# Second-pass weights read straight from fp32 by GpSimd's converting queue, in place of bf16 copies made in DRAM

## The edit

The four bf16 tensors in DRAM and the ten conversions of tiles 2 to 11 are gone. GpSimd issues ten loads of 1024 KB (bf16) directly from the fp32 inputs into SBUF: four for `WO` in tile 14, after the statistic of slot 3; two for `WKK` and two for `WR` after slot 7; two for `WF` in tile 15 after slot 5. SyncE no longer loads them. The waits on TensorE and VectorE name the last piece of each weight.

```diff
 # SyncE
                 if i == LAST:
                     s.wait_ge(*at("pd", LAST - 1, 1, 3))
                     load_gated(1)
-                    s.wait_ge(*at("pq", LAST, 3))
-                    s.wait_ge(*at("cv", 5))
-                    s.dma_start(out=WKK[:, :], in_=wkbf_d[:, :]).then_inc(*landed("wk", 0))
-                    s.wait_ge(*at("cv", 7))
-                    s.dma_start(out=WR[:, :], in_=wrbf_d[:, :]).then_inc(*landed("wr", 0))
                 store_gated(*parts[0])
                 store_gated(*parts[1])
-                if i == NT - 2:
-                    s.wait_ge(*at("pv", i + 1, 1, 3))
-                    for n in range(4):
-                        s.wait_ge(*at("cv", n))
-                    for n in range(2):
-                        s.dma_start(out=WO[:, n * 8192:(n + 1) * 8192],
-                                    in_=wobf_d[:, n * 8192:(n + 1) * 8192]).then_inc(*landed("wo", n))
...
-                    s.wait_ge(*at("pg", LAST, 1, 1))
-                    s.wait_ge(*at("cv", 9))
-                    s.dma_start(out=WF[:, :], in_=wfbf_d[:, :]).then_inc(*landed("wf", 0))
 # GpSimd, in the loop over tiles i and slots n, after gate_stat(i, c, h)
-                    if n == 3 and 2 <= i <= 11:
-                        if i >= 3:
-                            g.wait_ge(*at("cv", i - 3))
-                        g.dma_start(out=conv[i - 2][0], in_=conv[i - 2][1]).then_inc(*landed("cv", i - 2))
+                    if (i, n) == (LAST - 1, 3):
+                        g.wait_ge(*at("pv", LAST, 1, 3))
+                        for k in range(4):
+                            g.dma_start(out=WO[:, k * 4096:(k + 1) * 4096],
+                                        in_=wo_d[:, k * 4096:(k + 1) * 4096]).then_inc(*landed("wo", k))
+                    if (i, n) == (LAST - 1, 7):
+                        g.wait_ge(*at("pq", LAST, 3))
+                        for k in range(2):
+                            g.dma_start(out=WKK[:, k * 4096:(k + 1) * 4096],
+                                        in_=wkk_d[:, k * 4096:(k + 1) * 4096]).then_inc(*landed("wk", k))
+                        for k in range(2):
+                            g.dma_start(out=WR[:, k * 4096:(k + 1) * 4096],
+                                        in_=wr_d[:, k * 4096:(k + 1) * 4096]).then_inc(*landed("wr", k))
+                    if (i, n) == (LAST, 5):
+                        g.wait_ge(*at("pg", LAST, 1, 1))
+                        for k in range(2):
+                            g.dma_start(out=WF[:, k * 4096:(k + 1) * 4096],
+                                        in_=wf_d[:, k * 4096:(k + 1) * 4096]).then_inc(*landed("wf", k))
 # VectorE, scale_wo (TensorE's waits on wk, wr and wf change in the same way)
-                    v.wait_ge(*at("wo", 1))
+                    v.wait_ge(*at("wo", 3))
```

More of the change, by code:

```diff
@@ L108, in build @@
     cols_d = dt("cols", [128, 32], F32, kind="ExternalInput")
[L109 to L112, removed]
     og_d = dt("og", [L, 2048], BF16)
@@ L450, in _ @@
             g.wait_ge(*at("cst", 0))
[L451 to L454, removed]
             for i in range(NT):
@@ L780, in k_product @@
                 if j == 0:
-                    t.wait_ge(*at("wk", 0))
+                    t.wait_ge(*at("wk", 1))
                 t.wait_ge(*at("vxk", j, 7))
@@ L794, in r_product @@
                 if j == 0:
-                    t.wait_ge(*at("wr", 0))
+                    t.wait_ge(*at("wr", 1))
                 t.wait_ge(*at("vxr", j, 7))
@@ L807, in f_product @@
                 if j == 0:
-                    t.wait_ge(*at("wf", 0))
+                    t.wait_ge(*at("wf", 1))
                 t.wait_ge(*at("vh", j, 1))
```

## The computation

```python
# gated linear attention, 4 heads, key width 256, value width 512 per head
q = heads(x @ Wq) * dk**-0.5;  k = heads(x @ Wk);  v = heads(x @ Wv)
gk = logsigmoid(x @ gk_w1 @ gk_w2 + gk_b2) / 16
S_t = S_{t-1} * exp(gk_t) + k_t v_t^T          # recurrence over the 4096 tokens
o_t = q_t S_t
o = rmsnorm(o) * g_norm_w * silu(x @ Wg)
x = layernorm(x + o @ Wo)
# feed-forward with a shift by one token (x_prev)
xr = mu_r*x + (1-mu_r)*x_prev;  xk = mu_k*x + (1-mu_k)*x_prev
x = layernorm(x + sigmoid(xr @ W_r) * (relu(xk @ W_k)**2 @ W_v))
```

## Baseline

| what | value |
| --- | --- |
| median of 3 runs | 1454.36 us (1454.19 to 1454.52) |
| the profiled execution's own time | 1454.93 us |
| its span, slowest core (all cores: 1450.3 to 1453.4) | 1453.4 us |
| granted TensorE clock by core | 0.989 to 0.991 |
| PE busy | 1407.1 us, 97% of the span |
| DVE / ACT / POOL busy | 873.6 / 616.3 / 238.7 us |
| share of PE in the chain that ended last | 94% |
| queue of SyncE (hardware): moved, share of 16 DMA engines | 93.90 MB, 27.8% |
| queue of GpSimd (software): moved, share of 16 DMA engines | 31.98 MB, 14.3% |

### Profiler output for the unedited kernel

How to read it: one execution, slowest core, us unless ns; L and a number is a source line. 1 busy time by engine, 2 the same in 40 slices (tenths; PEclk the granted TensorE clock), 3 DMA queues, 4 the chain that set the end, 5 groups by cost and what they waited for, 6 DMA issues and landing times.

```text
span 1453.4 us, 25789 instructions; the slowest of 8 cores (1450.3 to 1453.4 us)
## 1 busy us (share of the span) xinstructions
PE 1407.1 (97%) x8320; PEld 790.9 (54%) x8320; DVE 873.6 (60%) x1428; ACT 616.3 (42%) x977; POOL 238.7 (16%) x659
## 2 busy tenths in 40 slices
PE   4999999999999999999999989999999999999995
PEld 1664565565565565565556554555555555555553
DVE  1466676676666666667667673655555555555554
ACT  1536446446445455554644613323333333333332
POOL 3011111111111111111111112122222222222212
PEclk8999999999999999999999999999999999999998
DMA  9971142243234134144112197255564545444411
GB/s 140 168 135 37 30 81 52 50 75 69 49 66 71 40 66 81 30 66 81 37 30 52 52 242 211 69 116 118 113 127 114 119 102 106 106 102 102 102 44 58
DMA packets 158279, 127.52 MB, mean 88 GB/s; under 512 B 135235, under 2 KB 135619, under 8 KB 154822
## 3 DMA queue, kind: packets, MB, share of 16 engines
q1 hardware_dynamic: 151670, 93.90, 27.8%
q0 software_dynamic: 6480, 31.98, 14.3%
HBM read 91.25 MB, written 44.04 MB: 93 GB/s over the span
## 4 chain that ended last, share of the span: by engine, by line
PE 94%; DMA 2%; issue 1%; DVE 1%; POOL 1%; ACT 1%; DVEq 0%; POOLq 0%; ACTq 0%
PE PS L522 29%; PE PS L542 15%; PE PS L606 15%; PE PS L788 8%; PE PS L801 8%; PE PS L814 7%; PE PS L582 4%; PE PS L596 4%; PE PS L576 2%; DMA WV<-wv 2%; PE PS L512 1%; PE PS L564 1%; PE PS L497 0%; DVE SB L1129 0%; DVE WO L1145 0%
## 5 line engine op out<-in xcount | busy, mean ns | idle before, releaser
L1120 DVE SCALAR_TENSOR_TENSOR U<-U,EAC,PS 128x512 f32<-128x512 f32 x240 | 168.7, 744 | 129.0 <-PE PS L596 128.9
L522 PE MATMUL PS<-WG,XB 128*128 128x512 bf16 x1024 | 241.7, 379 | 0.0
L522 PE MATMUL PS<-WV,XB 128*128 128x512 bf16 x992 | 230.6, 383 | 8.0 <-DMA WV<-wv 6.6
L606 PE MATMUL PS<-WO,OT 128*128 128x512 bf16 x1024 | 227.0, 382 | 4.2 <-DVE WO L1145 4.2
L606 PEld LDWEIGHTS PS<-WO,OT 128*128 128x128 bf16 x1024 | 100.4, 98 | 126.0 <-issue 6.7
L522 PEld LDWEIGHTS PS<-WG,XB 128*128 128x128 bf16 x1024 | 99.1, 98 | 120.1 <-issue 3.0
L522 PEld LDWEIGHTS PS<-WV,XB 128*128 128x128 bf16 x992 | 96.8, 99 | 123.0 <-issue 15.7
L884 ACT ACTIVATE OG<-PS 128x512 bf16<-128x512 f32 x128 | 76.4, 597 | 174.5 <-PE PS L582 167.6
L403 POOL TENSOR_SCALAR MSQ<-SSQ 128x1 f32<-128x1 f32 x128 | 25.1, 196 | 754.5 <-ACT OG L884 754.4
L874 ACT ACTIVATE GR<-PS 128x512 bf16<-128x512 f32 x128 | 76.3, 597 | 139.6 <-PE PS L522 135.0
L1137 DVE SCALAR_TENSOR_TENSOR OG<-PS,RSD,GR 128x512 bf16<-128x512 f32 x128 | 96.1, 751 | 60.9 <-POOL RSD L406 58.6
(11 more groups left out here) (106 smaller groups left out, 1592.4 us busy)
## 6 DMA issues: line engine op xcount, KB each, us to landing
og<-OG SPq DMA_DIRECT2D x64, 256.0 KB, 2.4
XY<-x SPq DMA_DIRECT2D x16, 1024.0 KB, 5.9
out<-XY SPq DMA_DIRECT2D x31, 512.0 KB, 3.6
XB<-xt POOLq DMA_DIRECT2D x16, 512.0 KB, 6.0
WG<-wg POOLq DMA_DIRECT2D x4, 1024.0 KB, 72.3
wobf<-wo POOLq DMA_DIRECT2D x4, 1024.0 KB, 10.8
WO<-wobf SPq DMA_DIRECT2D x2, 2048.0 KB, 12.2
WV<-wv POOLq DMA_DIRECT2D x3, 1024.0 KB, 28.5
```

Source lines behind the costliest of these rows:

```text
L522: mm = t.matmul(bank(b), XB[i % 3][:, k * 256 + c * 128:k * 256 + c * 128 + 128], W[:, g * 4096 + k * 512:g * 4096 + (k + 1) * 512], start ...
L606: mm = t.matmul(PS[:, b * 512 + n * 512:b * 512 + (n + 1) * 512], OT[j % 2][:, k * 256 + c * 128:k * 256 + c * 128 + 128], WO[:, n * 8192 ...
L1120: v.scalar_tensor_tensor(us, us, EAC[pi % 3][:, m * 2 + pc:m * 2 + pc + 1], bank(DB[e]), ALU.mult, ALU.add).then_inc(*did("vst", i, c, h, e))
```

## A guess before measuring

The prediction took TensorE, 97% busy, to bound the kernel. It added one wait of 33 us at the seam to 1454.4 us, giving 1487 us, with a range of 1464 to 1500.

## Measured

The kernel now needs 4.4% more time.

The changed kernel takes 1529.18 us (median of five runs; 1507.09 to 1647.6), the kernel before 1454.36 us. Runs in which the cores of one die were held back at a lower clock are left out of every ratio here, which leaves 1507.09, 1516.41 and 1529.18 us of the changed kernel. The ratio is 1.0435 (95% interval 1.0356 to 1.0514): slower. The run of 1529.18 us is the profiled one. There the cores spread from 1482.5 to 1527.6 us (before: 1450.3 to 1453.4), and the slowest sets the time.

A forecast was written before the change was run, and what follows sets the result against it.

The forecast's parts named there:

- the conversions in the first pass gave nothing back when removed: First pass: the ten conversions ran under a TensorE 97% busy without being waited for, so removing them gains nothing.
- the wait would be for OT: Seam of the passes: OT of tile 0, issued after the key transposes near 861 us, lands only near 890.
- WO itself would cost about 8 us: Seam: WO lands about 860 us with transposes in between, then scalings and a gate take some 5 us; about 8 alone.
- TensorE waits from 857 to about 890: 33 us: Seam, first product on WO: TensorE, in order, waits for OT of tile 0, landing near 890 us; 33 us.
- a steady 170 GB/s: Converting queue at the seam: the rate it wrote at the start with the DMA engines almost to itself.
- WKK, WR and WF then land before their use: After the seam's wait: these three weights land before their use; no further time was added for them.
- The rival to the other side: Seam: transposes get their share, WO lands by 855 us, tile 15's gaps absorb the stall; 1453 us, chance of faster 0.04.

## Review

### Why the prediction was wrong

The main cause of the outcome: converting loads of fp32 on GpSimd's queue, at the seam of the passes, hold back the transposing loads on SyncE's queue for as long as they last. The DMA engines serve the two queues packet by packet (624 to 625 packets in 23 us on core 2), and a packet is 8 KB on one and 256 bytes on the other. TensorE waited 42.0 us for the transposed `og` (OT) on the slowest core. It was shown from both sides: with eight converting transfers that nobody reads beside the unchanged kernel, the time went from 1454.8 to 1528.3 us in the one run, and that wait came up at 46.5 us; with the same loads on the same queue at the same places, but from bf16 copies, the profiled run took 1456.61 us and the first product on WO started at 857.06 us, as before. The turns by packets alone are not enough for the harm: with the bf16 copies they went 262 to 262 in 6 us, 0.34 us for a packet of GpSimd's queue instead of 0.58, and WO had landed by 847 us instead of 860 (core 2 of the change).

Point by point:

- That the conversions in the first pass gave nothing back when removed held: from 200 to 700 us the DMA engines of the kernel before were busy 0.26 to 0.45 of the time, and PE over 98%. With WO put back and the six other conversions gone, the first product on WO came at 857.43 us (857.34 before). The change moved fewer bytes (117.03 MB against 127.52 MB by DMA) and was slower; the bytes went from where the engines had room to where they had none.
- That the wait would be for OT, and that WO itself would cost about 8 us, held: VectorE waited 8.6 us for WO on the slowest core (8.3 to 10.8 us on seven cores, 15.8 on core 7), and TensorE 42.0 us for OT. With WKK and WR issued later the wait for OT was 6.4 us.
- The step that failed is the term "TensorE waits from 857 to about 890: 33 us". It took the converting queue as drained at 880 to 890 us by a steady 170 GB/s. On cores 2 and 4 it came out so: first WO products at 886.36 and 885.66 us, 28 to 29 us late, spans of 1482.5 and 1485.4 us. Core 1, shifted by a low clock ahead of the seam, took as long as these from issuing WO to that product, 57.1 us (58.4 and 57.8 on cores 2 and 4; 27.3 before). On the five others this took 71.4 to 81.5 us, and the time is that of the slowest core. On core 5 WR landed 48.6 us after its issue, at 902 us, and the first product started at 906.62 us, 49.3 us late: the term was short by 16 us there. On the slowest core the way from WO's issue to that product took 48.2 us longer than before, where 33 were forecast.
- Where the 33 us nearly came out, the path was not the forecast one, and that is luck. The key transposes were to land near 861 us, 27.7 us after their issue, and OT to crawl from there until the queue drains. On core 2 the key transposes took 37.4 us to land (median of four), SyncE came to OT only at 877.36 us, and OT landed in 8.5 us, as without a neighbour.
- What made the five cores later is seen in the busy time of 870 to 880 us, on core 2 and then core 5; the last three columns are the granted clock, the DMA share and GB/s.

```profile
870.00:880.00 10.00, 0.00 (x0) 0.00 (x0) 0.00 (x0) 0.00 (x0) 0.00 (x0) 0.50 1.04 195
```

```profile
870.00:880.00 10.00, 0.00 (x0) 0.00 (x0) 0.00 (x0) 0.00 (x0) 0.00 (x0) 0.50 0.33 55
```

  Both cores wait, but core 2 moves 195 GB/s and core 5 moves 55. From 855 to 878 us core 5 moved 42 GB/s with both queues at work, 104 converting packets to 1235 of the transposes: not packet for packet. In the packet records 15 converting packets of this stretch took 12.7 to 17.1 us each, where most took 0.62; there are 16 DMA engines. Cores 0 and 3 have 15 such packets of 8 to 18 us each and core 6 has 13; cores 1, 2 and 4 have none, and neither have the profiled runs of the four other kernels that were tried. On core 7 it looked like this between 885 and 900 us, by queue:

```profile
q1 hardware_dynamic: 509, 0.12, 142.7%
q0 software_dynamic: 31, 0.22, 7.2%
```

  The 31 converting packets took 7.2% of the time of 16 engines: about what one engine carries. The transposes' packets took 0.67 us each on average meanwhile (142.7% of 16 engines' time over 509), and 0.02 us from 903 to 908 us, when all but the last converting packets were through. It looks as if everything goes at the pace of one engine that still has converting packets to serve; no run tests this. Why an engine falls behind on some cores and not on others was not tried, and stays open.
- "WKK, WR and WF then land before their use" held for the weights but missed what they do on the way. The load of WF fell beside the transposes of y, and 6.1 us were lost behind the first WO product on core 5 and 6.5 us on core 0. Of these, 3.6 and 4.0 us are the wait of the first product on WKK for what VectorE makes of those transposes; the rest goes with a lower granted clock, 0.91 instead of 1.00 in the 20 us around that wait. With WO alone put back, this kind of loss was nearly all that was left: 1466.67 us, with a wait of 8.1 us at that product.
- The profiled run has 19.5 us more that the prediction could not hold: a clock of 0.80 to 0.82 on two cores between 40 and 200 us, ahead of the change's place. It is in the median. The slowest of the six other cores took 1513.9 us. The two other runs, at 1507.09 and 1516.41 us, show no core below 0.970 over the span, and are still above the range that ended at 1500 us.
- The rival to the other side, that the transposes would get their share and the time end at 1453 us, fell. On core 2 they got every second packet, and it was 3% of the bytes.

### What to carry to other kernels

Before a load is moved onto another queue, look at what small-packet transfer is in flight beside it and who waits for that: the turn goes by packets, so a transpose of 256-byte packets next to 8 KB packets got 3% of the bytes here. How long that lasts decides: beside loads from bf16 the turns were the same, the queue was empty sooner, and nothing was lost. A conversion that looks like wasted traffic can be well placed if it runs where the DMA engines have room (0.26 to 0.45 busy here), and its removal badly placed if the same bytes then fall on a seam. On several cores, forecast the slowest one: three cores here met the estimate of the wait, and five did not.

### What the runs showed of the hardware

- SyncE's and GpSimd's queues alternated packet for packet over packets of 256 bytes and 8 KB alike: 624 to 625 on core 2 of the change, 341 to 341 beside converting transfers that nobody reads, 262 to 262 beside loads from bf16. In the slow stretch of core 5 they did not: 104 to 1235.
- With fp32 sources, the last piece of WO (4.19 MB in all) landed 27.7 to 35.2 us after its issue, by core; from the same queue at the same place with bf16 sources it landed after 14.1 to 17.6 us.
- A full converting queue delays the issuing too: one transposing load of OT kept SyncE's queue busy for 40.94 us instead of 7.14.
- Five of eight cores had stretches of about 10 to 25 us in which loads were under way and little moved (24 GB/s over 15 us on core 7, 42 over 23 us on core 5). On four of the five, 13 to 15 converting packets stood for 8 to 18 us in the records, and most others took 0.62 us.
- While TensorE waited, its granted clock stood at 0.50, the 1.2 GHz level, and the first eight products after the wait took 3.57 us on cores 0 and 5; eight took 1.89 us in the seam of the kernel before, at full clock.
